# A post-norm transformer layer: the last batch's attention cut by query chunk, new issue tables, and FP4 rounding factors made on VectorE

### What is the reference?

```python
def _reference_tuple_inner(x, W_dq, W_uq, W_dkv, W_uk, W_uv, W_o):
    ...
    c_kv = x @ W_dkv.T
    q = x @ W_dq.T @ W_uq.T
    q_lat = jnp.einsum('bqhd,hdl->bhql', q, k_eff)
    attn = jnp.einsum('bhql,bkl->bhqk', q_lat, c_kv) / sqrt(hs)
    attn = jnp.where(causal[None, None], attn, -jnp.inf)
    attn = jax.nn.softmax(attn, axis=-1)
    y_lat = jnp.einsum('bhqk,bkl->bhql', attn, c_kv)
    y = jnp.einsum('bhql,hld->bqhd', y_lat, v_eff).reshape(B, T, C)
...
def fp4_quant_dequant(x):      # blocks of 16 along the last dim
    scale = jnp.max(jnp.abs(xb), axis=-1, keepdims=True) / 6.0
    scale = jnp.maximum(scale, jnp.float32(1e-12))
    xn = xb / scale
    idx = jnp.searchsorted(_MID, jnp.abs(xn))
    q = _GRID[idx] * jnp.sign(xn) * scale
...
gate = fp4_linear(x, w_gate)
y = fp4_linear(x, w_up)
h = jax.nn.silu(gate) * y
return fp4_linear(h, w_down)
...
x = _layernorm(x + attention(x))
x = _layernorm(x + ffn(x))
```

### What was edited?

The last batch (only that one) is cut into seven units instead of four: head group 0 with both query chunks; then chunk 0 of groups 1 and 2, chunk 1 of group 1, chunk 0 of group 3, chunk 1 of group 2, chunk 1 of group 3. A chunk-0 unit has 5 tiles, a chunk-1 unit 13, so the batch still has 72 tiles, but all heads of chunk 0 are complete after tile 46. The first norm of chunk 0 and the gate, up, rounding and transpose of the first network tiles of that batch now have steps before 72, that is beside its own attention; what has a step of 72 or more runs in the tail. The list of maximum tiles is regrouped by chunk to allow this, the order of the DMAs for the last batch follows the units, and all tables of the other batches have new step numbers. The rounding's factor is made wholly on VectorE: the exponent by a tensor_scalar with an immediate mask in place of a tensor_tensor with a broadcast constant, followed by the max-and-multiply that GpSimd did in the body; the widened scale is a tensor_scalar with two immediates too. GpSimd keeps the add, the subtract and the scaling.

```diff
+    TILES = (range(0, 5), range(5, STEPS))
+    USUAL = [(a, (0, 1)) for a in range(QUADS)]
+    FINAL = [(0, (0, 1)), (1, (0,)), (2, (0,)), (1, (1,)), (3, (0,)), (2, (1,)), (3, (1,))]
+    def units(b):
+        return FINAL if b == B - 1 else USUAL
+    ORDER, UNIT_END, GROUPS, WEIGH, FREED, LAST_W = {}, {}, {}, {}, {}, {}
+    for b in (0, B - 1):
+        ORDER[b] = [(u, a, t) for u, (a, chunks) in enumerate(units(b)) for c in chunks for t in TILES[c]]
+        UNIT_END[b] = [max(n for n, tile in enumerate(ORDER[b]) if tile[0] == u) for u in range(len(units(b)))]
+        GROUPS[b] = [(a, c) for a, chunks in units(b) for c in chunks]
+        place = {(a, t): n for n, (_, a, t) in enumerate(ORDER[b])}
+        WEIGH[b] = sorted((place[a, w[0]] + W_STEP[k] - w[0], GROUPS[b].index((a, w[1])), k, a)
+                          for k, w in enumerate(W_LIST) for a in range(QUADS))
...
     LAST = {
-        "x1t": [1, 26], "down": [43, 43, 61, 62],
+        "x1t": [3, 27], "down": [44, 44, 62, 62],
...
     TAIL_FFN = {
-        "gate": [2, 5, 8, 11, 14, 17, 20, 23], "up": [3, 6, 9, 12, 15, 18, 21, 24], "clamp": [3, 6, 9, 12, 15, 18, 21, 24],
...
-        "hexp": [7, 10, 13, 16, 19, 22, 25, 28], "hround": [8, 11, 14, 17, 20, 23, 26, 29], "ht": [10, 13, 16, 19, 22, 25, 28, 31],
+        "gate": [63, 67, 69, 75, 80, 83, 86, 90], "up": [65, 69, 73, 77, 82, 85, 86, 94], "clamp": [64, 68, 71, 75, 80, 83, 86, 92],
...
+        "hexp": [69, 72, 74, 78, 84, 87, 91, 95], "hround": [69, 72, 74, 78, 85, 87, 92, 97], "ht": [71, 74, 78, 80, 87, 90, 97, 97],
     }
     TAIL_LAST = {
-        "x1t": [1, 12], "down": [20, 20, 32, 32],
+        "x1t": [61, 80], "down": [86, 86, 103, 103],
     }
...
-        "lnstat0": 4, "lnstat1": 4, "lnmean": 4, "lnrstd": 4, "lnnorm": 5, "xamax": 6, "xinv": 6, "xdiv": 6, "xexp": 7, "xround": 7,
+        "lnstat0": [52, 76], "lnstat1": [52, 76], "lnmean": [54, 76], "lnrstd": [54, 77], "lnnorm": [55, 77], "xamax": [55, 79], "xinv": [56, 79],
+        "xdiv": [57, 79], "xexp": [57, 79], "xround": [58, 79],
...
     TAIL_NORM2 = {
-        "zstat0": [21, 33], "zstat1": [21, 33], "zmean": [21, 33], "zrstd": [21, 33], "znorm": [22, 34],
+        "zstat0": [86, 108], "zstat1": [86, 103], "zmean": [86, 108], "zrstd": [86, 110], "znorm": [87, 110],
...
+    schedule = [[[] for _ in range(BODY)] for _ in range(B + 1)]
+    def stage(b, at, kind, k):
+        if b + at // BODY >= 0:
+            schedule[b + at // BODY][at % BODY].append((kind, b, k))
+    for b in range(B):
+        for g, (a, c) in enumerate(GROUPS[kind_of(b)]):
+            end = WEIGH[kind_of(b)][LAST_W[kind_of(b)][g]][0]
+            stage(b, end + OUT[c], "out", g)
+            stage(b, end + YN[c], "yn", g)
+        for u, end in enumerate(UNIT_END[kind_of(b)]):
+            stage(b, end - STEPS - LEAD + MT, "mt", u)
+        for kind, steps in NEXT.items():
+            for c, at in enumerate(steps):
+                stage(b, at - BODY, kind, c)
+        if b < B - 1:
+            for kind, steps in [*FFN.items(), *LAST.items(), *NORM2.items()]:
+                for k, at in enumerate(steps):
+                    stage(b, at + BODY, kind, k)
+            for kind, steps in NORM.items():
+                for c, at in enumerate(steps):
+                    stage(b, at + BODY * c, kind, c)
+        else:
+            for table in (TAIL_FFN, TAIL_LAST, TAIL_NORM, TAIL_NORM2):
+                for kind, steps in table.items():
+                    for k, at in enumerate(steps):
+                        stage(b, at, kind, k)
...
+                if b == B - 1:
+                    for u in range(1, len(FINAL)):
+                        max_rows_in(b, u)
+                        if u == 2:
+                            residual_in(b, 1)
+                    for c in range(2):
+                        sp.wait_ge(fin_p.sem, fin_p.at(b - 1, c))
+                        sp.dma_start(out[b - 1, c * CHUNK:(c + 1) * CHUNK].rearrange("(n p) c -> p n c", p=P),
+                                     z[:, c, :, :]).then_inc(stored[c].sem, 16)
+                    continue
+                if b > 0:
...
-                nc.vector.scalar_tensor_tensor(h_wide[:, n, :], h_amax[:, n, :], DOWN / 6.0, least[:, :].to_broadcast([P, FB]),
-                                               ALU.mult, ALU.max).then_inc(hw_v.sem, 1)
+                nc.vector.tensor_scalar(h_wide[:, n, :], h_amax[:, n, :], DOWN / 6.0, DOWN * 1e-12, ALU.mult, ALU.max).then_inc(hw_v.sem, 1)
...
-                nc.vector.tensor_tensor(hc[:, n, :, :].rearrange("p n k -> p (n k)").bitcast(U32), hx[:, n, :, :].rearrange("p n k -> p (n k)").bitcast(U32),
-                                        exponent[:, :].to_broadcast([P, FF]), ALU.bitwise_and).then_inc(he_v.sem, 1)
+                nc.vector.tensor_scalar(hc[:, n, :, :].bitcast(U32), hx[:, n, :, :].bitcast(U32), EXPONENT, None, ALU.bitwise_and).then_inc(he_v.sem, 1)
+                dve.wait_ge(he_v.sem, he_v.at(b, t))
+                nc.vector.tensor_scalar(hc[:, n, :, :], hc[:, n, :, :], 1.0, ROUND, ALU.max, ALU.mult).then_inc(hc_v.sem, 1)
...
-            def rounded(dst, magic, sc_, ready, s0, s1, s2, s3, b, k):
+            def rounded(dst, magic, sc_, ready, s1, s2, s3, b, k):
                 pool.wait_ge(ready.sem, ready.at(b, k))
-                nc.gpsimd.tensor_scalar(magic, magic, 1.0, ROUND, ALU.max, ALU.mult).then_inc(s0.sem, 1)
-                pool.wait_ge(s0.sem, s0.at(b, k))
-                up_and_back(dst, magic, sc_, s1, s2, s3, b, k)
-            def up_and_back(dst, magic, sc_, s1, s2, s3, b, k):
                 nc.gpsimd.tensor_tensor(dst, dst, magic, ALU.add).then_inc(s1.sem, 1)
                 pool.wait_ge(s1.sem, s1.at(b, k))
                 nc.gpsimd.tensor_tensor(dst, dst, magic, ALU.subtract).then_inc(s2.sem, 1)
```

More of the change, by code:

```diff
@@ L64, in build @@
     BODY = QUADS * STEPS
[L68 to L71, removed]
+    S_LIST = [[(3, 0, p, 0, 4 * P)] for p in range(PAIRS)]
+    S_LIST += [[(0, 0, p, 0, P), (2, 0, p, P, 3 * P)] for p in range(PAIRS)]
+    S_LIST += [[(1, 0, p, 2 * P * p, 2 * P) for p in range(PAIRS)]]
+    S_LIST += [[(i, 0, p, 0, 4 * P)] for i in range(PER, NT) for p in range(PAIRS)]
+    S_LIST += [[(4, 1, p, 0, P), (6, 1, p, P, 3 * P)] for p in range(PAIRS)]
+    S_LIST += [[(5, 1, p, 2 * P * p, 2 * P) for p in range(PAIRS)]]
+    S_LIST += [[(7, 1, p, 0, 4 * P)] for p in range(PAIRS)]
     T_LIST = []
@@ L88, in build @@
     WS = len(W_LIST)
-    W_STEP = [3, 5, 6, 6, 10, 11, 12, 14, 16, 17, 17, 18]
+    W_STEP = [4, 5, 5, 6, 10, 11, 12, 15, 16, 17, 17, 18]
     assert len(W_STEP) == WS and all(at > w[0] for at, w in zip(W_STEP, W_LIST))
-    FREED = [max(n + 1 for n, w in enumerate(W_LIST) if t in [x for x, _ in w[3].values()]) for t in range(STEPS)]
-    LAST_W = [max(n for n, w in enumerate(W_LIST) if w[1] == c) for c in range(NC)]
     assert len(S_LIST) == STEPS and len(T_LIST) == STEPS
-    YN, MT, OUT, TAIL_YN = [10, 20], 13, [6, 18], 3
+    TILES = (range(0, 5), range(5, STEPS))
@@ new lines, in build @@
+    USUAL = [(a, (0, 1)) for a in range(QUADS)]
[10 more added lines that the diff above has]
+                          for k, w in enumerate(W_LIST) for a in range(QUADS))
+        FREED[b] = [max(m + 1 for m, (_, _, k, aa) in enumerate(WEIGH[b]) if aa == a and t in [x for x, _ in W_LIST[k][3].values()])
+                    for _, a, t in ORDER[b]]
+        LAST_W[b] = [max(m for m, w in enumerate(WEIGH[b]) if w[1] == g) for g in range(len(GROUPS[b]))]
@@ L134, in build @@
     }
[L135 to L142, removed]
@@ L143, in build @@
-    tail = [(TAIL_YN, "yn", -1, QUADS * NC - 1)] + [(at, kind, -1, 1) for kind, at in TAIL_NORM.items()]
-    for table in (TAIL_FFN, TAIL_LAST, TAIL_NORM2):
-        tail += [(at, kind, -1, n) for kind, steps in table.items() for n, at in enumerate(steps)]
+    schedule = [[[] for _ in range(BODY)] for _ in range(B + 1)]
[24 more added lines that the diff above has]
+                        stage(b, at, kind, k)
@@ L146, in build @@
     order = {k: n for n, k in enumerate((
-        "yn", "mt", "xt", "k", "krest", "q", "v", "x1t", "down", "ht", "up", "gate", "clamp", "ln", "sig", "h", "amax", "hinv", "hdiv",
+        "out", "yn", "mt", "xt", "k", "krest", "q", "v", "x1t", "down", "ht", "up", "gate", "clamp", "ln", "sig", "h", "amax", "hinv", "hdiv",
         "hexp", "hround", "lnstat0", "lnstat1", "lnmean", "lnrstd", "lnnorm", "xamax", "xinv", "xdiv", "xexp", "xround",
         "zstat0", "zstat1", "zmean", "zrstd", "znorm"))}
-    events.sort(key=lambda e: (e[0], order[e[1]]))
@@ L151, in build, with at_end @@
-    tail.sort(key=lambda e: (e[0], order[e[1]]))
+    for body in schedule:
+        for step in body:
+            step.sort(key=lambda e: (order[e[0]], e[1], e[2]))
     ON_PE = ("yn", "mt", "xt", "k", "q", "v", "x1t", "down", "ht", "up", "gate")
     def events_at(b, n):
```

(118 more changed lines are left out.)

88 lines of the change are left out of this document (36 added, 52 removed).

### What did one profiled run look like?

One profiled execution on the slowest core, in us unless ns is written; L12 is line 12 of the kernel. 1 busy time (PEld: TensorE's weight loads), 2 busy tenths in 40 slices (PEclk: granted clock), 3 DMA queues, 4 the chain that ended last, 5 costly groups with the idle time before them and its releaser, 6 DMA issues.

```text
span 731.0 us, 15146 instructions
## 1 busy us (share of the span) xinstructions
PE 555.1 (76%) x5863; PEld 256.0 (35%) x5863; DVE 520.3 (71%) x887; ACT 408.8 (56%) x598; POOL 373.0 (51%) x505
## 2 busy tenths in 40 slices
PE   4265998588898887888879888977988889781533
PEld 2132342233243333443324334333434343331413
DVE  0379888488688966797788767678899674268682
ACT  2310777377485765575567664755768568562320
POOL 4530023000647865665767956365688574633452
PEclk9755999899799998999999998899999999896665
DMA  3295006602110093020220380011200000000000
GB/s 105 67 239 128 2 3 143 162 2 53 53 45 17 2 204 102 1 53 16 55 73 2 80 206 21 2 53 31 67 17 1 4 1 2 16 16 0 0 15 14
DMA packets 34220, 37.88 MB, mean 52 GB/s; under 512 B 6390, under 2 KB 19766, under 8 KB 34150
## 3 DMA queue, kind: packets, MB, share of 16 engines
q1 hardware_dynamic: 33238, 36.39, 20.1%
q10 hardware_dynamic: 912, 0.54, 0.3%
HBM read 19.64 MB, written 16.78 MB: 50 GB/s over the span
## 4 chain that ended last, share of the span: by engine, by line
PE 31%; DVE 26%; POOL 21%; issue 12%; ACT 5%; DMA 3%; SPq 1%; POOLq 0%; DVEq 0%; ACTq 0%
DVE top L865 15%; PE yt_ps L580 8%; PE ring L544 4%; PE ring L561 4%; POOL hc L1225 3%; POOL hx L1233 2%; POOL hx L1231 2%; PE misc L519 2%; PE misc L490 2%; ACT probs L740 2%; PE misc L475 2%; POOL hx L1235 2%; PE ring L531 1%; PE misc L504 1%; POOL h L1295 1%
## 5 line engine op out<-in xcount | busy, mean ns | idle before, releaser
L865 DVE TENSOR_REDUCE top<-ring 128x2 f32<-128x1024 f32 (+3 forms) x384 | 350.4, 949 | 98.4 <-PE ring L531 60.4
L740 ACT ACTIVATE probs<-ring 128x1024 f32<-128x1024 f32 x288 | 292.0, 1025 | 119.7 <-PE ring L531 78.9
L580 PE MATMUL yt_ps<-probs,v_op 128*32 128x512 f32 (+3 forms) x1536 | 167.0, 524 | 0.6 <-ACT probs L740 0.6
L561 PE MATMUL ring<-q_op,k_op 59*128 59x512 bf16 (+3 forms) x768 | 122.5, 342 | 45.0 <-DVE top L865 29.8
L544 PE MATMUL ring<-k_op,q_op 56*128 56x512 f16 (+3 forms) x768 | 127.6, 355 | 33.7 <-DMA k_op<-scratch_k 17.8
L544 PEld LDWEIGHTS ring<-k_op,q_op 56*128 56x128 bf16 x768 | 38.2, 96 | 151.4 <-issue 92.9
L1284 POOL TENSOR_TENSOR r<-r,yq 128x128 f32<-128x128 f32 x32 | 16.1, 503 | 126.4 <-DVE yq L904 126.4
L561 PEld LDWEIGHTS ring<-q_op,k_op 59*128 59x128 f16 x768 | 37.5, 94 | 111.0 <-issue 55.8
L531 PE MATMUL ring<-ident,mask_s 64*128 64x64 bf16 x1024 | 59.1, 198 | 0.0
L531 PEld LDWEIGHTS ring<-ident,mask_s 64*128 64x128 bf16 x1024 | 47.5, 101 | 16.5 <-issue 4.7
L531 PEld LDWEIGHTS ring<-ident,mask_t 64*128 64x128 bf16 x1024 | 46.2, 99 | 17.9 <-issue 4.6
(11 more groups left out here) (187 smaller groups left out, 790.4 us busy)
## 6 DMA issues: line engine op xcount, KB each, us to landing
q_op<-scratch_q SPq DMA_DIRECT2D x32, 224.0 KB
k_op<-scratch_k SPq DMA_DIRECT2D x32, 224.0 KB
scratch_k<-k_part SPq DMA_DIRECT2D x32, 192.0 KB, 3.1
scratch_q<-q_part SPq DMA_DIRECT2D x32, 128.0 KB, 3.1
scratch_q<-q_part SPq DMA_DIRECT2D x16, 192.0 KB, 3.3
xp<-in_L_attn_x_dram SPq DMA_DIRECT2D x4, 512.0 KB, 5.1
r<-in_L_attn_x_dram SPq DMA_DIRECT2D x8, 256.0 KB, 2.7
out_dram<-z SPq DMA_DIRECT2D x8, 256.0 KB, 2.3
```

Source lines behind the costliest of these rows:

```text
L561: last = nc.tensor.matmul(ring[slot][:, e, at:at + n], k_op[lo:lo + rows, pair, j * P:(j + 1) * P], q_op[lo:lo + rows, pair, (c + 1) * CHU ...
L580: last = nc.tensor.matmul(yt_ps[32 * q:32 * (q + 1), lo:CHUNK], v_op[:, j, 4 * a + q, :], probs[:, (STEPS * a + tile) % P_RING, q % 2, at: ...
L740: nc.scalar.activation(probs[:, n % P_RING, :, :], ring[(2 * n + 1) % 3][:, :, :], ACT.Exp, scale=SCALE).then_inc(t_exp.sem, 1)
L865: last = nc.vector.tensor_reduce(top[:, kc, :, p, i], ring[slot][:, :, at:at + n], AX.X, ALU.max)
```

### What were the times without the change?

| what | value |
|---|---|
| time, median of 2 | 731.17 us (729.77 to 732.57) |
| the profiled execution | 733.43 us, span in the profile 731.0 us |
| PE busy | 555.1 us (76%) |
| DVE busy | 520.3 us (71%) |
| ACT busy | 408.8 us (56%) |
| POOL busy | 373.0 us (51%) |
| chain that ended last, by engine | PE 31%, DVE 26%, POOL 21%, issue 12%, ACT 5% |
| mean granted TensorE clock | 0.883 of full speed |

### What was expected?

TensorE and VectorE together were taken to bound the body, a chain of dependent stages the tail. From 731 us: 16 less in the tail, 3 back, 7 less for body and shorter chain, giving 711 us, between 698 and 726.

### Did it help?

New time over old: 0.9457, so faster.

The changed kernel takes 690.56 us (median of 11 runs, 686.7 to 692.69) against 729.96 us for the kernel before beside it; the ratio is 0.9457, 95% interval 0.9429 to 0.9485. The profiled execution took 689.74 us, with a span of 687.9 us.

A forecast was written before the change was run, and what follows sets the result against it.

The forecast's parts named there:

- the faster body and the tail's shorter chain: Body and tail: one joint term of 7 us gained, since GpSimd is seldom what the attention waits for.
- a risk: New step tables: if they fit worse, with the tail's gain mostly lost too, the kernel takes 735 us.
- The factor leaves GpSimd: Body: 33.5 us in 24 pieces of 1.4 us moves from GpSimd to VectorE, counted within a 7 us gain.
- The premise that the attention seldom waits for GpSimd: Body: GpSimd is seldom what the attention waits for, so only 7 us counted, including the tail's shorter chain.
- The exchange itself: Body, VectorE: takes the factor at 0.39 us, regains most as the exponent drops from 0.63 to about 0.4 us.
- The tail: After the last output transpose: 63 to 66 us instead of 80, with chunk 1's norm at 17 to 20; 16 gained.
- The 80 us: Tail of the kernel before, as the prediction put it; base for its 16 us gain.
- About 3 us back: Last batch's attention: extra TensorE work, where it is already busy 12.8 of 15 us, gives back about 3 us.
- VectorE did have room: Last 15 us before 651: VectorE busy 10.2, leaving room for chunk 0's norm and about two and a half tiles.
- its strongest way to miss: Last batch: small units and added network stages hold up TensorE's queue; most tail gain lost, body no faster, about 728 us.

### Why was the prediction wrong?

It named 711 us with a range of 698 to 726; the kernel takes 690.56. The direction was right. The predicted gain was 20 us, the measured one 39 to 41, and two terms of the sum were mis-sized in opposite directions.

**The main cause of the measured outcome is the new step numbers of the first three batches, which the prediction hardly priced.** It counted 7 us for the faster body and the tail's shorter chain together, and put them down to the factor; for the new numbers it had no term and named them only as a risk. With the old step numbers put back and all else of the change kept, the kernel takes 733.36 us: they are worth 43 us. By the traces, what they remove are waits in TensorE's queue, where the network's and the projections' products stand between the score tiles: a product that needs a bank or an operand too early holds the attention behind it. With the projections' numbers alone put back, TensorE waits 4.5 us in each middle body for VectorE to free the bank of the q projection, the twelve steps around it take 36 instead of 28 us, and the kernel 719.47 us. More than the idle time went: the granted TensorE clock was 0.95 and 0.93 in the two middle bodies before and is 1.00 after, with PE busy 131.8 and 135.0 us before and 125.3 and 125.2 after. That is 16 of the 36 us gained in these two bodies; the other 20 are idle time of TensorE. The Trainium skill, "TensorE: Matmul & The Clock Gate", in "Part 1: The HAM clock gate", says that the clock is full or half and is granted by how busy TensorE has recently been. The traces agree: each clock record before and after is 1.00 or 0.50 of full speed, and the share of full speed is below 1.00 in the middle bodies with more idle time. No run changes the waits without the clock, so how much of the idle time the lower clock itself brings stays open.

**"The factor leaves GpSimd" as the source of the body's gain: wrong.** Put back on GpSimd in the first three batches, with 46 us of work there, it leaves the time at 690.3 us. Only beside the old step numbers is it worth 14 us (747.74 against 733.36 us). The premise that the attention seldom waits for GpSimd was thus right for the new numbers, and the gain was put down to the wrong part. The exchange itself was sized roughly right: the exponent fell from 0.634 to 0.447 us (0.4 had been estimated), but the factor takes 0.508 us on average on VectorE in this kernel and not 0.39. The Trainium skill, "VectorE: DVE Perf Modes", in the tier table, says that tensor_scalar on fp32 in SBUF runs at twice the rate of tensor_tensor. The traces agree in direction and not in full: the 128x512 exponent fell from 779 to 480 ns, a factor of 1.6, and the 128x352 one from 634 to 447 ns, a factor of 1.4.

**The tail: right.** It was put at 63 to 66 us from the last output transpose (the transpose of the attention's last output) to the end; that transpose is now at 623.9 us and the span ends at 687.9, so 64 us. Of it, chunk 1's norm took 19.7 us (17 to 20 predicted), its four tiles 31.2 us or 7.8 each (8.2 predicted), the last down product and what follows 13.1 us (13 predicted). The 80 us it was set against were mis-added: from the same transpose, at 652.5 us, to the end at 731.0 the kernel before takes 78.5 us, so the gain from this mark is 14 to 15 us and not 16. The 18 us of the windows view count from the last exponential.

**"About 3 us back" for the network's work beside the last body: wrong by a factor of nine.** With the last batch uncut the last body takes 119 us instead of 146, so the cut costs 27 us of body for 18 us of tail, and the kernel without it is faster, 680.39 against 690.56 us. VectorE did have room; that was the wrong resource to look at. TensorE is busy 12.5 us more in the last body and idle 14.5 us more. Score maxima of short units hand over through one buffer and six small DMAs each, and the trace shows ScalarE waiting 10.3 us for those and TensorE 5.7 us behind it; chunk 0's norm adds a chain in TensorE's queue, with a wait of 3.8 us. These waits are read from the trace; no run removes them alone. The prediction named this very loss as its strongest way to miss, at 728 us; it came true in the mechanism, but was hidden by a body gain that the same sentence had set to nothing.

In sum, from 731 us: 4, 16 and 20 us less in the first three bodies; 13 us less in the last body with all of the change but the cut (132 to 119 us) and 27 more from the cut; 18 less in the tail. That is 687 us against a span of 687.9. What stays open besides the clock's part is how single numbers divide the loss: the network's table put back alone loses 33 us, the other four 37 and all five 43, so the parts do not add.

### What carries over to other kernels?

Where several pipelines share in-order queues by a table of step numbers, the numbers themselves can be a first-order term. The work that moved did not show what they were worth here; what pointed at it in the old trace is the idle time of the engine that bounds (25 us of each middle body), what it waits for, and the granted clock in that stretch. That such a reading gives the right price beforehand was not tried. Before moving work from a tail under a body, look for the hand-overs that the new cut multiplies (one buffer, small DMAs), and time the uncut variant with all else new: a change of several parts can hide a losing one.

### What was unexpected of the hardware?

In the two middle bodies of the kernel before, TensorE had waits of up to 2.9 us for VectorE and up to 4.2 us before issues, and 4.5 us with the old projections' numbers, and the granted clock over these bodies was between 0.93 and 0.96. In the kernel after, where no wait there is over 1.7 us, it stayed at 1.00 through both bodies (281 us). But with the network's old numbers alone it was 0.96 with no wait over 2.3 us, so one long wait is not needed for the loss; there TensorE was idle 22 of 153 us in each body, against 16 of 141 and 15 of 140.

The factor's instruction, one form and size on VectorE, has no single duration. In the kernel after it took (shortest, median, longest in ns):

```profile
L1040 DVE TENSOR_SCALAR hc<-hc x32: 343/344/981, 218.4 to 669.8; 128x352 f32<-128x352 f32 x32
```

Of the 32, 21 took 343 to 346 ns. The six that ran while GpSimd was at its own rounding steps of a network tile (the instructions that write `hx`) took 970 to 981 ns each. The mean of 508 ns is a mix of these, and so was the 392 ns of the kernel before from which the prediction worked: seven of 327 to 344 ns and one of 807 ns, beside the same GpSimd steps.
